# Recommendation tower, eight cores: last transposes of z between two tiles, T2's column tiles in two PSUM banks, VectorE's register loads spread

### What is the reference?

```python
e = stack([tbl_f[ids[:, f]] for f in range(8)], axis=1)          # 512 x 8 x 1024
t = tanh(relu(e[:, not_idx] @ Wn1 + bn1) @ Wn2 + bn2)            # n1, n2
iv = e.at[:, not_idx].set(t)
fuse = lambda pairs, W1, b1, W2, b2: relu(concat(iv[:, pairs[:, 0]], iv[:, pairs[:, 1]]) @ W1 + b1) @ W2 + b2
z = (fuse(and_pairs, Wa1, ..).sum(1) + fuse(or_pairs, Wo1, ..).sum(1) + rest of the fields) / count   # a1, a2, o1, o2
h = relu(concat(z, dense_ctx) @ W_top1 + b_top1)                 # T1: 1040 x 512
h = relu(h @ W_top2 + b_top2)                                    # T2: 512 x 256
y = h @ W_top3                                                   # 256 x 1
```

### What was edited?

Three things are moved. On TensorE, the transposes of z's last part stand between T1's tile 4 and tile 5 instead of behind tile 5. T2's two column tiles go to two PSUM banks instead of one, the products are ordered so that column tile 0 ends three products before column tile 1, and each has its own signal for its ReLU on ScalarE. On VectorE, all eight register loads leave the place ahead of ex: two (field) follow ex, two (slot) follow the first add_rest, one stands ahead of unit 4's low part, one ahead of unit 5's, and the last two behind unit 5's, ahead of the low part of hid. The number of matmuls, transfers and bytes is the same.

```diff
@@ -211,7 +211,7 @@
         z_ps = [acc[0][:, 0:BANK], acc[0][:, BANK:BANK + BANK // 2], acc[1][:, 0:BANK // 2]]
         z_tps = [tps[0][:, 0:2, :].rearrange("p k (j b) -> p (k j) b", j=2), tps[0][:, KH, :].rearrange("p (k b) -> p k b", k=2),
                  tps[0][:, 2, :].rearrange("p (k b) -> p k b", k=2)]
-        h2_ps = [acc[1][:, BANK + f * R:BANK + f * R + R] for f in range(D2 // P)]
+        h2_ps = [acc[1 - f][:, BANK:BANK + R] for f in range(D2 // P)]
         y_ps = acc[1][0:1, BANK // 2:BANK // 2 + R]
 
         ident = con[:, C_IDENT:C_IDENT + P]
@@ -427,15 +427,13 @@
                 hi_pass(u, z_ps[part], both_of(or2, k0))
                 lo_pass(u, z_ps[part], both_of(or2, k0), u in U_Z).then_inc(unit_used, 1)
 
-            def t1_unit(u):
-                _, k0, tiles, _, _ = UNITS[u]
+            def t1_tile(u, k):
                 pe.wait_ge(raw_in[u % IN_FLIGHT], 16 * (u // IN_FLIGHT + 1))
-                for k in range(k0, k0 + tiles):
-                    for f in range(D1 // P):
-                        at = (k - k0) * D1 + f * P
-                        ins = pe.matmul(h1_ps[f], w_raw[:, RAW_AT[u] + at:RAW_AT[u] + at + P], z[:, k, :], start=False, stop=k == KT - 1 and f % 2 == 1)
-                        if k == KT - 1 and f == 1:
-                            ins.then_inc(h1_done, 1)
+                for f in range(D1 // P):
+                    at = RAW_AT[u] + (k - UNITS[u][1]) * D1 + f * P
+                    ins = pe.matmul(h1_ps[f], w_raw[:, at:at + P], z[:, k, :], start=False, stop=k == KT - 1 and f % 2 == 1)
+                    if k == KT - 1 and f == 1:
+                        ins.then_inc(h1_done, 1)
                 return ins
 
             def z_transposes(part):
@@ -450,27 +448,38 @@
             z_transposes(0)
             o2_unit(U_Z[1])
             pe.wait_ge(z_set, 1)
-            t1_unit(U_T1).then_inc(unit_used, 1)
-            t1_unit(U_T1 + 1).then_inc(unit_used, 1)
+            for k in range(KH):
+                ins = t1_tile(U_T1 + k // 2, k)
+                if k % 2 == 1:
+                    ins.then_inc(unit_used, 1)
             z_transposes(1)
-            for u in range(U_T1 + 2, U_Z[2] + 1):
+            for u in range(U_Z[2] - 2, U_Z[2] + 1):
                 o2_unit(u)
             pe.wait_ge(z_set, 2)
-            t1_unit(U_Z[2] + 1).then_inc(unit_used, 1)
+            t1_tile(U_Z[2] + 1, 4)
             z_transposes(2)
+            t1_tile(U_Z[2] + 1, 5).then_inc(unit_used, 1)
             pe.wait_ge(z_set, 3)
-            t1_unit(U_T2 - 2).then_inc(unit_used, 1)
-            t1_unit(U_T2 - 1).then_inc(h1_done, 1)
-
-            for u in (U_T2, U_T2 + 1):
-                pe.wait_ge(raw_in[u % IN_FLIGHT], 16 * (u // IN_FLIGHT + 1))
-                pe.wait_ge(h1_set, u - U_T2 + 1)
-                for i in range(2):
-                    for f in range(D2 // P):
-                        at = RAW_AT[u] + i * D2 + f * P
-                        ins = pe.matmul(h2_ps[f], w_raw[:, at:at + P], h1[:, 2 * (u - U_T2) + i, :],
-                                        start=u == U_T2 and i == 0 and f == 0, stop=u == N_UNIT - 1 and i == 1 and f == D2 // P - 1)
-            ins.then_inc(h2_done, 1)
+            t1_tile(U_T2 - 2, 6).then_inc(unit_used, 1)
+            t1_tile(U_T2 - 1, 7).then_inc(h1_done, 1)
+
+            def t2_product(k, f):
+                u = U_T2 + k // 2
+                at = RAW_AT[u] + k % 2 * D2 + f * P
+                return pe.matmul(h2_ps[f], w_raw[:, at:at + P], h1[:, k, :], start=k == 0, stop=k == D1 // P - 1)
+
+            pe.wait_ge(raw_in[U_T2 % IN_FLIGHT], 16 * (U_T2 // IN_FLIGHT + 1))
+            pe.wait_ge(h1_set, 1)
+            t2_product(0, 0)
+            t2_product(1, 0)
+            t2_product(0, 1)
+            pe.wait_ge(raw_in[(U_T2 + 1) % IN_FLIGHT], 16 * ((U_T2 + 1) // IN_FLIGHT + 1))
+            pe.wait_ge(h1_set, 2)
+            t2_product(2, 0)
+            t2_product(3, 0).then_inc(h2_done, 1)
+            t2_product(1, 1)
+            t2_product(2, 1)
+            t2_product(3, 1).then_inc(h2_done, 1)
             for f in range(D2 // P):
                 pe.wait_ge(h2_set, f + 1)
                 ins = pe.matmul(y_ps, con[:, C_W3 + f:C_W3 + f + 1], h2[:, f, :], start=f == 0, stop=f == D2 // P - 1)
@@ -600,8 +609,8 @@
                 act.wait_ge(h1_done, h + 1)
                 act.activation(h1[:, 2 * h:2 * h + 2, :], tps[1][:, h * KH, :].rearrange("p (f b) -> p f b", f=2),
                                ACT.Relu).then_inc(h1_set, 1)
-            act.wait_ge(h2_done, 1)
             for f in range(D2 // P):
+                act.wait_ge(h2_done, f + 1)
                 act.activation(h2[:, f, :], h2_ps[f], ACT.Relu, bias=con[:, C_B2 + f:C_B2 + f + 1]).then_inc(h2_set, 1)
             act.wait_ge(y_done, 1)
             act.copy(y_row[:], y_ps).then_inc(y_set, 1)
@@ -678,16 +687,15 @@
             dve.tensor_copy(w_rest[R:P, :], by_pair[R:P, :, 1]).then_inc(rest_weights, 1)
             dve.wait_ge(rest_weights, 1)
 
-            field = [dve.value_load(ints_i[0:1, I_FIELD + j:I_FIELD + j + 1], min_val=0, max_val=NF - 1) for j in range(2)]
-            dve.wait_ge(entry_set, 1)
-            slot = [dve.value_load(slot_entry[0:1, s:s + 1], min_val=0, max_val=NE - 1) for s in range(NPAIR)]
-
 
             dve.wait_ge(extras_hi, 1)
             dve.scalar_tensor_tensor(out=ex[:], in0=ex_hi[:].bitcast(F32), scalar=extras_raw[:, X_LESS:X_LESS + 1],
                                      in1=extras_raw[:, 0:X_W], op0=ALU.mult, op1=ALU.add).then_inc(extras_lo, 1)
+            field = [dve.value_load(ints_i[0:1, I_FIELD + j:I_FIELD + j + 1], min_val=0, max_val=NF - 1) for j in range(2)]
             weights_lo(0)
             add_rest(1)
+            dve.wait_ge(entry_set, 1)
+            slot = [dve.value_load(slot_entry[0:1, s:s + 1], min_val=0, max_val=NE - 1) for s in range(2)]
             for g in range(2, NG):
                 dve.wait_ge(emb_tp, 2 * g + 2)
                 dve.tensor_copy(entries[:, halved(1), 2 * g:2 * g + 2, :].rearrange("p k j b -> p k (j b)"),
@@ -705,8 +713,11 @@
                 weights_lo(1 + h)
             weights_lo(3)
             add_rest(3)
+            slot += [dve.value_load(slot_entry[0:1, s:s + 1], min_val=0, max_val=NE - 1) for s in range(2, 3)]
             weights_lo(4)
+            slot += [dve.value_load(slot_entry[0:1, s:s + 1], min_val=0, max_val=NE - 1) for s in range(3, 4)]
             weights_lo(5)
+            slot += [dve.value_load(slot_entry[0:1, s:s + 1], min_val=0, max_val=NE - 1) for s in range(4, NPAIR)]
             dve.wait_ge(hid_hi, 1)
             dve.tensor_tensor(hid[:, LO, halved(0), :], tps[0][:, halved(0), :], hid[:, HI, halved(0), :].bitcast(F32),
                               ALU.subtract).then_inc(hid_lo, 1)
```

### Where does the old version spend its time?

One profiled execution on the slowest core, in us unless ns is written; L12 is line 12 of the kernel. 1 busy time (PEld: TensorE's weight loads), 2 busy tenths in 40 slices (PEclk: granted clock), 3 DMA queues, 4 the chain that ended last, 5 costly groups with the idle time before them and its releaser, 6 DMA issues.

```text
span 130.0 us, 1633 instructions; the slowest of 8 cores (128.1 to 130.0 us)
## 1 busy us (share of the span) xinstructions
PE 115.0 (88%) x587; PEld 94.2 (72%) x587; DVE 94.5 (73%) x100; ACT 82.5 (63%) x86; POOL 4.3 (3%) x8
## 2 busy tenths in 40 slices
PE   0796369999999992999999999999989998999893
PEld 0794257788877870778888868867867984799891
DVE  0820975799798896789999879976779997917100
ACT  3073836964987679959967797765579686316012
POOL 0660000000000000000000000000000000000000
PEclk9999955599999999779999999999999999999998
DMA  6799999999999999999999999999999999994000
GB/s 75 177 294 302 319 330 348 330 340 358 343 345 345 353 330 338 343 353 343 345 338 345 338 352 343 328 310 323 342 336 339 331 342 332 306 340 178 30 0 0
DMA packets 7538, 38.56 MB, mean 297 GB/s; under 512 B 975, under 2 KB 1103, under 8 KB 4204
## 3 DMA queue, kind: packets, MB, share of 16 engines
q1 hardware_dynamic: 6786, 36.23, 83.3%
q0 software_dynamic: 576, 2.10, 5.3%
q10 hardware_dynamic: 170, 0.16, 0.4%
HBM read 38.48 MB, written 0.00 MB: 296 GB/s over the span
## 4 chain that ended last, share of the span: by engine, by line
PE 50%; DMA 39%; ACT 4%; issue 2%; DVE 1%; POOLq 1%; POOL 1%; ACTq 0%
DMA w_raw<-stream 29%; PE acc L291 22%; PE acc L298 14%; DMA e_rows<-table,e_idx 9%; PE tps L436 6%; ACT w_hi L489 2%; PE tps L306 2%; PE acc L302 2%; DMA ints_i<-ints 2%; PE acc L471 2%; PE tps L445 1%; PE tps L311 1%; POOL e_rows L273 1%; POOLq L118 1%; DVE w_lo L623 1%
## 5 line engine op out<-in xcount | busy, mean ns | idle before, releaser
L623 DVE TENSOR_TENSOR w_lo<-w_raw,w_hi 128x2048 fp32r<-128x2048 f32 (+2 forms) x39 | 73.7, 1906 | 13.4 <-ACT w_hi L489 13.0
L489 ACT CAST w_hi<-w_raw 128x2048 fp32r<-128x2048 f32 (+2 forms) x39 | 62.0, 1600 | 19.7 <-DMA w_raw<-stream 17.1
L298 PE MATMUL acc<-w_lo,or 128*128 128x512 f32 (+1 forms) x56 | 14.2, 367 | 0.7 <-DVE w_lo L623 0.7
L291 PE MATMUL acc<-w_hi,or 128*128 128x512 f32 (+1 forms) x56 | 14.6, 373 | 0.0
L298 PEld LDWEIGHTS acc<-w_lo,or 128*128 128x128 f32 x56 | 9.6, 188 | 3.4 <-DVE w_lo L623 1.9
L291 PE MATMUL acc<-w_hi,and_first 128*128 128x512 f32 x32 | 9.4, 430 | 2.6 <-ACT and_first L497 2.6
L291 PEld LDWEIGHTS acc<-w_hi,or 128*128 128x128 f32 x56 | 9.3, 189 | 2.1 <-issue 0.9
L316 PE MATMUL tps<-con 128*128 128x128 f32 x36 | 6.7, 375 | 4.0 <-DMA con<-consts 4.0
L306 PE MATMUL tps<-con,e_rows 128*128 128x128 f32 x32 | 6.1, 354 | 4.4 <-DMA e_rows<-table,e_idx 4.4
L291 PEld LDWEIGHTS acc<-w_hi,and_first 128*128 128x128 f32 x32 | 6.6, 211 | 4.5 <-ACT and_first L497 3.1
L316 PEld LDWEIGHTS tps<-con 128*128 128x128 f32 x36 | 6.5, 203 | 4.0 <-DMA con<-consts 4.0
(11 more groups left out here) (106 smaller groups left out, 126.7 us busy)
## 6 DMA issues: line engine op xcount, KB each, us to landing
w_raw<-stream SPq DMA_DIRECT2D x26, 1024.0 KB, 16.4
w_raw<-stream SPq DMA_DIRECT2D x14, 512.0 KB, 17.8
w_raw<-stream SPq DMA_DIRECT2D x6, 256.0 KB, 16.0
con<-consts ACTq DMA_DIRECT2D x1, 102.5 KB, 3.2
e_rows<-table,e_idx POOLq DMA_INDIRECT x4, 9.4
extras_raw<-extras ACTq DMA_DIRECT2D x1, 48.5 KB
top_sb<-top SPq DMA_DIRECT2D x1, 38.2 KB
ints_i<-ints SPq DMA_DIRECT2D x1, 8.5 KB, 2.2
```

The costliest lines, as they stand in the source:

```text
L291: ins = pe.matmul(dst, x_of(i), w_hi[:, HI_AT[u] + i * n:HI_AT[u] + (i + 1) * n], start=False, stop=stop and i == tiles - 1)
L298: ins = pe.matmul(dst, x_of(i), w_lo[:, RAW_AT[u] + i * n:RAW_AT[u] + (i + 1) * n], start=False, stop=stop and i == tiles - 1)
L489: act.copy(w_hi[:, HI_AT[u]:HI_AT[u] + n], w_raw[:, RAW_AT[u]:RAW_AT[u] + n]).then_inc(hi_set, 1)
L623: dve.tensor_tensor(w_lo[:, RAW_AT[u]:RAW_AT[u] + n], w_raw[:, RAW_AT[u]:RAW_AT[u] + n], w_hi[:, HI_AT[u]:HI_AT[u] + n].bitcast(F32), ALU. ...
```

### What were the times without the change?

| What | Value |
|---|---|
| Median of 3 runs | 132.02 us (131.62 to 134.34) |
| Profiled execution, its own time | 131.97 us |
| Span in the trace, slowest core (core 5) | 130.0 us; 128.1 to 130.0 us over the cores |
| Mean granted TensorE clock, by core | 0.943 to 0.987 |
| TensorE busy | 115.0 us (88%) |
| VectorE busy | 94.5 us (73%) |
| ScalarE busy | 82.5 us (63%) |
| DMA | 38.56 MB, mean 297 GB/s |
| Chain that ended last | PE 50%, DMA 39%, ACT 4%, DVE 1%, the rest issue and POOL |

### What did the forecast say?

The DMA stream was taken to bound the kernel until near 118 us, then a chain of small steps. Savings of 0.35 and 0.24 us, together 0.6 us, gave 131.4 us, 8 times in 10 between 130.6 and 132.3 us.

### Faster or slower?

New time over old: 0.9913, so faster.

The changed kernel takes 131.25 us (median of 21 runs, 130.46 to 135.81) against 132.64 us before on the same chip (21 runs, 131.62 to 139.36). The ratio is 0.9913 with a 95% interval of 0.9886 to 0.9939, so about 1.15 us less (0.0087 x 132.6), between 0.8 and 1.5 us. In some executions of either kernel two or more cores run at a granted clock near 0.82 and the time is some per cent longer; ratios and intervals leave these out. The profiled execution took 131.25 us and has a span of 129.1 us on its slowest core (127.2 to 129.1 us), against 131.97 and 130.0 us before.

What follows compares the result with a forecast made beforehand.

Steps and rivals of the forecast that it cites:

- The weight stream bounds the kernel up to about 118 us: From slice 3 to 36: DMA stays busy at about 340 GB/s whatever the engines do; only the chain behind can shorten.
- Moving z's last transposes ahead of tile 5: T1's last two tiles: ScalarE's copy of z's last part runs under tile 5, so the 0.35 us wait goes.
- the transposes would not wait for VectorE in their new place: Between T1's tiles 4 and 5: no wait, since VectorE reads out z's last part during tile 4.
- T2 in two banks hides one ReLU and one half of the last product: T2's end: column tile 0 done three products earlier hides its ReLU and half the last product; about 0.24 us goes.
- Taking eight register loads away in the head brings nothing: Head, VectorE: the loads fill 5.31 us, but TensorE wants ex only at 21 us, so no gain.
- The last two loads put the low part of hid: At 37.81 us: hid's low part comes about 1.3 to 1.5 us later, and TensorE waits some 0.7 us.
- A delay at that place vanishes later: Behind hid's low part: TensorE's wait of some 0.7 us should vanish, as it later waits for arriving weights anyway.
- The slower side of the forecast: Four loads at 32 to 39 us: their 2.65 us vanishes nowhere, giving 134.1 us; slower by over 2% had chance 0.02.

### Why was the prediction right, and where its steps were off?

The main cause of the measured gain is that the chain of small steps behind the weight stream got shorter, by 0.77 us: from T1's tile 4 to the copy of y it took 7.59 us before and 6.82 us after, on all eight cores of both traces. The kernel took 1.15 us less (ratio 0.9913, 0.9886 to 0.9939); a second comparison of the same two kernels gave 0.9951 (0.9896 to 1.0006). The forecast was 131.4 us, 0.6 us less than the 132.02 us known then, and 131.25 us was measured. That these two times lie 0.15 us apart is in part luck: the gain was about twice the forecast one, and the kernel before, over 21 runs, came out at 132.64 us, 0.6 us above the value that the forecast started from. What the forecast had right is where the time goes and why.

1. *The weight stream bounds the kernel up to about 118 us, and only the chain behind it can shorten the time.* This held. T1's tile 4 starts at 119.76 us on the average of the eight cores, before and after. The kernel with T1 and T2 changed and the loads left alone had, within the intervals, the whole gain: ratio 0.9938 (0.9900 to 0.9976), 0.91 us less in the span averaged over the cores, 6.82 to 6.83 us of chain.

2. *Moving z's last transposes ahead of tile 5 takes away TensorE's wait of 0.35 us.* The mechanism was right and the term too small. The wait went, and with it 0.21 us more: the 32 matmuls of T1's last four tiles took 3.73 us with a pause in the middle and 3.52 us without one. With this part alone the stretch from tile 4 to T2's start fell from 4.71 to 4.14 us. The prediction took the idle time from the row and left out the overlap that a pause takes away: on the chain of waits the 16 matmuls behind it took 2.00 us, the 16 ahead of it 1.73 us. That the transposes would not wait for VectorE in their new place was right; no idle time stands ahead of them.

3. *T2 in two banks hides one ReLU and one half of the last product, 0.24 us.* It gave 0.20 us: 2.88 to 2.68 us from T2's start to the copy of y, with the rest of the change and, on the six of eight cores that kept their clock, alone. Before, two products took 0.49 us on the chain behind the first ReLU; now one takes 0.29 us behind the second. The 0.24 us was half of the pair's 0.48 us, but one product by itself costs more than half of two. No ReLU left the chain: the second one had already run beside the first product, and one stands ahead of the last product in both kernels. The second bank is more than a matter of space: the Trainium skill ("PSUM — Partial Sum Buffer", section "PSUM bank collisions raise a hardware error") says that ScalarE and TensorE must not touch one bank at the same time in the same quadrant, and here the first ReLU starts at 126.00 us, while TensorE writes column tile 1 until 126.64 us. No run here shows such a collision, and one bank with the early ReLU was not tried.

4. *Taking eight register loads away in the head brings nothing, as ex is wanted much later.* This held within what was measured. With the loads' move alone the ratio was 1.002 (0.9973 to 1.0067), with ex formed at 7.5 us instead of 12.7 us; TensorE's first product on ex started at 21.15 us on core 5 of the kernel before.

5. *The last two loads put the low part of hid (N2's right-hand side) 1.3 to 1.5 us later, and TensorE waits some 0.7 us for it.* This step failed. The prediction took 0.66 us a load, 5.31 us over eight, and added it to VectorE's work. But the loads are not work of the datapath, the part of the engine that computes: hid's low part followed the subtraction of 2.29 us without a gap, two loads between them. TensorE did not wait for hid on any core. With eight loads at that place the gap was 2.5 to 2.7 us, about what they need beyond the subtraction: some 4.9 us from its start, 0.61 us each. In the head, where VectorE had no long instruction under way, the eight had filled 5.31 us. The Trainium skill says the same of instructions that the sequencer handles alone ("PSUM — Partial Sum Buffer", section "Engine vs sequencer instructions"): the sequencer waits only until earlier ones are dispatched, not until they are complete. If a register load is taken for such an instruction, two of them behind a 2.29 us subtraction cost nothing, and the trace agrees. The Trainium skill also has about 600 ns as the floor of a `tensor_load` ("DMA: Bandwidth & Descriptors", section "Latency and other measured facts"). That this is the instruction behind the loads here is an assumption; the trace has 5.31 us for eight, 0.66 us each.

6. *A delay at that place vanishes later, as TensorE then waits for weights.* Right in the main, though not at once, and the change itself had no delay to absorb. With six more loads at that place, eight in all, TensorE waited 1.93 to 2.01 us for hid. Against the changed kernel, on another chip, N2 then began 1.8 us later on average, the AND step 0.9 us later and T1's tile 4 0.1 us later. The slower side of the forecast, 134.1 us by a delay of 2.65 us carried to the end, failed for both reasons.

What stays open is the rest of 1.15 - 0.77 = 0.38 us. The first comparison's interval begins at 0.81 us, just above the chain's 0.77 us; the second one reaches from -0.1 to 1.4 us. Averaged over the cores the gain is 0.91 us with the loads left alone and 0.95 us with the whole change, each give or take 0.2 to 0.3 us. One candidate for it was seen and not isolated: on 3 of 24 cores with the pause in T1 TensorE's clock fell to half during T2, told below, and on none of 40 without it.

### What carries over to other kernels?

Behind the last transfer, every hand-over counts in full and shows itself to the hundredth of a microsecond on all cores, even where the time of the slowest core cannot resolve it: put the step that waits for another engine (a transpose and its copy) under products that are ready, and count the overlap that TensorE loses behind the pause (0.21 us here) as well as the pause (0.35 us). Register loads are paid for when they stand alone, and not as far as they fit under a long instruction of the same engine (here two under 2.29 us did, eight did not); what they push back matters as far as the stages behind have no wait to swallow it. A gap in a row is a price for its place, not for the operation.

### What did the runs show of the hardware?

TensorE's granted clock can fall during the last products, and that is dear. In the kernel with the loads alone, core 5 took T2 at half clock. The timeline, and the windows view ahead of T2 and over it (start:end us, length, busy of PE, PEld, DVE, ACT, POOL, granted clock, DMA share, GB/s):

```profile
127.43 3.23 PE L471 MATMUL acc<-h,w_raw 128*128 128x64 f32 x16
```

```profile
121.00:127.00 6.00, 5.64 (x50) 5.51 (x50) 0.82 (x2) 0.49 (x2) 0.00 (x0) 1.00 0.08 31
127.40:130.70 3.30, 3.25 (x17) 3.07 (x16) 0.00 (x0) 0.28 (x2) 0.00 (x0) 0.57 0.02 5
```

The 16 matmuls took 3.23 us in place of 1.97 us, at a mean clock of 0.57, close to the lower of the two levels, 1.2 GHz in place of 2.4; the fall came about 0.5 us into T2, from 1.00 to 0.50. The 6 us from 121.0 to 127.0 us had been granted in full, with TensorE busy for 5.64 us of them. From T2 to the copy of y this core took 4.26 us instead of 2.89 us. A fall during T2 was seen on 3 of the 24 core traces of kernels with the pause in T1 (this one, and two cores with T2's new order alone, 1.15 and 1.57 us over their 2.68 us), and on none of 40 without it: the changed kernel twice, T1 and T2 without the loads, T1 alone, and the eight loads (where two cores ran at 0.81 through the whole tail). The mean of 1.4 us times 3 in 24 would be 0.17 us a core, about what the mean spans lost beyond the chain. But the fall itself is not tied to the pause: on 31 more of the 64 traces, 8 of the 24 and 23 of the 40, the clock fell 0.2 to 1.8 us behind TensorE's last product, where it costs nothing. Three cases are few, and the kernel before itself had the pause and none of them on its eight cores, so that the pause brings the fall forward is a guess.

A register load on VectorE takes about 0.6 to 0.7 us (an estimate: 5.31 us for eight in the head, 4.9 us for eight at N2's start), and it runs beside a long instruction that is under way: two behind one of 2.29 us left no gap, eight left 2.5 to 2.7 us.
